# Fifty pixel tiles in place of 49: ten tiles of 416 to 508 pixels where nine of 512 stood

## What was changed

The tiles get their widths from a list. Twenty of 512 pixels come first, then ten of 508, 504, 496, 480, 464, 448, 440, 432, 420 and 416 (4,608 together, which is nine times 512), then twenty of 512. Buffers keep their size of 512; every instruction on a tile takes the tile's width of them. The diff, cut to its core (`add_bias`, `rows_in` and the last store are cut in the same way):

```diff
-TILES = B * PIX // T
+WIDTHS = [T] * 20 + [508, 504, 496, 480, 464, 448, 440, 432, 420, 416] + [T] * 20
+TILES = len(WIDTHS)
+STARTS = [sum(WIDTHS[:t]) for t in range(TILES + 1)]
...
+def tile_of(pixel):
+    return max(t for t in range(TILES) if STARTS[t] <= pixel)
...
 def first_tile(n):
-    return n * PIX // T
+    return tile_of(n * PIX)
...
-                z = z_ps[:, q % ZB]
+                z = z_ps[:, q % ZB, 0:WIDTHS[t]]
...
-                    hi, lo = x_hi[:, t % 2, j], x_lo[:, t % 2, j]
+                    hi, lo = x_hi[:, t % 2, j, 0:WIDTHS[t]], x_lo[:, t % 2, j, 0:WIDTHS[t]]
...
-                    y = y_ps[:, m]
+                    y = y_ps[:, m, 0:WIDTHS[t]]
...
-                    nc.tensor.matmul(y, w2_hi[:, e, k, ms], h_lo[:, slot], start=first, stop=False)
-                    nc.tensor.matmul(y, w2_lo[:, e, k, ms], h_hi[:, slot], start=False, stop=False)
-                    ins = nc.tensor.matmul(y, w2_hi[:, e, k, ms], h_hi[:, slot], start=False, stop=last)
+                    nc.tensor.matmul(y, w2_hi[:, e, k, ms], h_lo[:, slot, 0:WIDTHS[t]], start=first, stop=False)
+                    nc.tensor.matmul(y, w2_lo[:, e, k, ms], h_hi[:, slot, 0:WIDTHS[t]], start=False, stop=False)
+                    ins = nc.tensor.matmul(y, w2_hi[:, e, k, ms], h_hi[:, slot, 0:WIDTHS[t]], start=False, stop=last)
...
-            nc.vector.scalar_tensor_tensor(hid[:, q % HIDS], z_ps[:, q % ZB], b1_sb[:, e, k:k + 1], coef,
+            nc.vector.scalar_tensor_tensor(hid[:, q % HIDS, 0:w], z_ps[:, q % ZB, 0:w], b1_sb[:, e, k:k + 1], coef,
                                            ALU.add, ALU.mult).then_inc(scaled, 1)
...
-            nc.scalar.activation(h_hi[:, q % RING], hid[:, q % HIDS], ACT.Relu).then_inc(hhi_ready, 1)
+            w = WIDTHS[q // TILE_CHUNKS]
+            nc.scalar.activation(h_hi[:, q % RING, 0:w], hid[:, q % HIDS, 0:w], ACT.Relu).then_inc(hhi_ready, 1)
```

More of the change, by code:

```diff
@@ L33, in pieces @@
 def pieces(t):
-    parts, at = [], T * t
-    while at < T * (t + 1):
+    parts, at = [], STARTS[t]
+    while at < STARTS[t + 1]:
         b, lo = divmod(at, PIX)
-        n = min(PIX - lo, T * (t + 1) - at)
-        parts.append((b, lo, n, at - T * t))
+        n = min(PIX - lo, STARTS[t + 1] - at)
+        parts.append((b, lo, n, at - STARTS[t]))
         at += n
@@ L59, in gate_of @@
     return n if n < 2 else 1 + n // 2
+def tile_of(pixel):
+    return max(t for t in range(TILES) if STARTS[t] <= pixel)
 def first_tile(n):
-    return n * PIX // T
+    return tile_of(n * PIX)
 def last_tile(n):
-    return ((n + 1) * PIX - 1) // T
+    return tile_of((n + 1) * PIX - 1)
 def conv_moe(nc, x, gate_w, gate_b, w1, b1, w2, b2, out):
@@ L492, in scale @@
                 dve.wait_ge(rows_loaded[t % 2], 16 * (t // 2 + (1 if t % 2 else 2)))
-            coef = rows[:, t % 2, e]
+            w = WIDTHS[t]
+            coef = rows[:, t % 2, e, 0:w]
             if q >= HIDS:
@@ L497, in scale @@
                 dve.wait_ge(early_done, q + 1)
-                nc.vector.tensor_tensor(hid[:, q % HIDS], early[:, q], coef, ALU.mult).then_inc(scaled, 1)
+                nc.vector.tensor_tensor(hid[:, q % HIDS, 0:w], early[:, q, 0:w], coef, ALU.mult).then_inc(scaled, 1)
                 return
             dve.wait_ge(z_ready, q + 1)
-            nc.vector.scalar_tensor_tensor(hid[:, q % HIDS], z_ps[:, q % ZB], b1_sb[:, e, k:k + 1], coef,
+            nc.vector.scalar_tensor_tensor(hid[:, q % HIDS, 0:w], z_ps[:, q % ZB, 0:w], b1_sb[:, e, k:k + 1], coef,
                                            ALU.add, ALU.mult).then_inc(scaled, 1)
@@ L507, in split_h_hi @@
             act.wait_ge(scaled, q + 1)
-            nc.scalar.activation(h_hi[:, q % RING], hid[:, q % HIDS], ACT.Relu).then_inc(hhi_ready, 1)
+            w = WIDTHS[q // TILE_CHUNKS]
+            nc.scalar.activation(h_hi[:, q % RING, 0:w], hid[:, q % HIDS, 0:w], ACT.Relu).then_inc(hhi_ready, 1)
         def split_h_lo(dve, q):
             dve.wait_ge(hhi_ready, q + 1)
-            nc.vector.scalar_tensor_tensor(h_lo[:, q % RING], hid[:, q % HIDS], 0.0, h_hi[:, q % RING].bitcast(f32),
+            w = WIDTHS[q // TILE_CHUNKS]
+            nc.vector.scalar_tensor_tensor(h_lo[:, q % RING, 0:w], hid[:, q % HIDS, 0:w], 0.0,
+                                           h_hi[:, q % RING, 0:w].bitcast(f32),
                                            ALU.max, ALU.subtract).then_inc(hlo_ready, 1)
@@ L517, in add_bias @@
             for m in range(NJ):
-                xs = res[:, t % 2, m]
-                lk.inc(nc.vector.scalar_tensor_tensor(xs, rows[:, t % 2, E], bias_gap[:, m:m + 1], xs,
+                xs = res[:, t % 2, m, 0:WIDTHS[t]]
+                lk.inc(nc.vector.scalar_tensor_tensor(xs, rows[:, t % 2, E, 0:WIDTHS[t]], bias_gap[:, m:m + 1], xs,
                                                       ALU.mult, ALU.add))
@@ L528, in add_product @@
                     dve.wait_ge(tail_product, m + 1)
-                xs = res[:, t % 2, m]
-                nc.vector.scalar_tensor_tensor(xs, y_ps[:, m], bias01[:, 1, m:m + 1], xs,
+                xs = res[:, t % 2, m, 0:WIDTHS[t]]
+                nc.vector.scalar_tensor_tensor(xs, y_ps[:, m, 0:WIDTHS[t]], bias01[:, 1, m:m + 1], xs,
                                                ALU.add, ALU.add).then_inc(out_ready, 1)
@@ L554, in rows_in @@
                 sp.wait_ge(scaled, TILE_CHUNKS * (t - 1))
-            sp.dma_start(rows[:, t % 2], rows_dram[0:ROWS, T * t:T * (t + 1)].unsqueeze(0).to_broadcast(
-                [P, ROWS, T])).then_inc(rows_loaded[t % 2], 16)
+            sp.dma_start(rows[:, t % 2, :, 0:WIDTHS[t]], rows_dram[0:ROWS, STARTS[t]:STARTS[t + 1]].unsqueeze(
+                0).to_broadcast([P, ROWS, WIDTHS[t]])).then_inc(rows_loaded[t % 2], 16)
         def place_of(sp, n):
@@ L875, in _ @@
                 sp.wait_ge(out_ready, NJ * (TILES - 1) + m + 1)
-                sp.dma_start(out_v[B - 1][:, m, PIX - T:PIX], res[:, (TILES - 1) % 2, m]).then_inc(stored, 16)
+                sp.dma_start(out_v[B - 1][:, m, PIX - WIDTHS[-1]:PIX],
+                             res[:, (TILES - 1) % 2, m, 0:WIDTHS[-1]]).then_inc(stored, 16)
             sp.wait_ge(stored, 16 * (parts_to(TILES - 2) + NJ))
```

## What the kernel has to compute

```python
x = x + conv_ref(_gn(x), ...)      # x: (32, 384, 28, 28), _gn: 32 groups

def conv_ref(x, gate_w, gate_b, w1, b1, w2, b2):      # E = 4, HID = 384, K = 2
    scores = softmax(x_flat @ gate_w + gate_b, -1)
    top_v, top_i = top_k(scores, K)
    top_w = softmax(top_v, -1)
    wmap = top_w.T.reshape(K, b, h, w)
    present = (top_i[:, :, None] == arange(e)[None, None, :]).any(0)
    coef = einsum('ke,kbhw->ebhw', present, wmap)
    hdn = relu(einsum('bchw,edc->ebdhw', x, w1) + b1)
    y = einsum('ebdhw,eod->ebohw', hdn, w2) + b2
    return einsum('ebohw,ebhw->bohw', y, coef)
```

## Baseline

| | before |
|---|---|
| time, median of 3 (lowest to highest) | 2458.89 us (2458.67 to 2459.12) |
| span of the profiled execution | 2456.9 us |
| PE (TensorE matmul) busy | 2443.2 us, 99% |
| PEld (TensorE weight load) busy | 2012.2 us, 82% |
| DVE (VectorE) busy | 1372.8 us, 56% |
| ACT (ScalarE) busy | 462.6 us, 19% |
| granted TensorE clock | 1.00 in every stretch looked at |
| chain that ended last | PE 98%, DVE 1%, DMA 1% |

### Its profile

One profiled execution on the slowest core, in us unless ns is written; L12 is line 12 of the kernel. 1 busy time (PEld: TensorE's weight loads), 2 busy tenths in 40 slices (PEclk: granted clock), 3 DMA queues, 4 the chain that ended last, 5 costly groups with the idle time before them and its releaser, 6 DMA issues.

```text
span 2456.9 us, 27415 instructions
## 1 busy us (share of the span) xinstructions
PE 2443.2 (99%) x11368; PEld 2012.2 (82%) x11368; DVE 1372.8 (56%) x2637; ACT 462.6 (19%) x735; POOL 53.3 (2%) x36
## 2 busy tenths in 40 slices
PE   8999999999999999999999999999999999999999
PEld 6888888888888888888888888888888888888887
DVE  8755546455554656546555464555546465465443
ACT  3211111111211121111111121112111211111111
POOL 0000000000000000000000000000000000000000
PEclk9999999999999999999999999999999999999999
DMA  5222022211222113121220223112221131212210
GB/s 185 90 85 100 28 90 83 102 67 51 75 85 92 67 51 119 41 92 67 86 98 27 91 80 105 67 51 71 89 92 67 51 115 45 92 67 67 78 47 26
DMA packets 127516, 189.55 MB, mean 77 GB/s; under 512 B 16032, under 2 KB 80800, under 8 KB 127392
## 3 DMA queue, kind: packets, MB, share of 16 engines
q1 hardware_dynamic: 127392, 187.80, 22.3%
HBM read 146.03 MB, written 41.75 MB: 76 GB/s over the span
## 4 chain that ended last, share of the span: by engine, by line
PE 98%; DVE 1%; DMA 1%; ACT 0%; issue 0%; POOL 0%; SPq 0%; DVEq 0%; POOLq 0%
PE y_ps L473 16%; PE y_ps L474 16%; PE y_ps L475 16%; PE z_ps L454 16%; PE z_ps L455 16%; PE z_ps L456 16%; PE g_ps L313 1%; PE z_ps L431 0%; DMA rows<-rows_dram 0%; DMA x_raw<-in_x 0%; DMA rows_dram<-wrow 0%; PE z_ps L894 0%; POOL rstd L280 0%; DVE res L530 0%; DVE h_lo L512 0%
## 5 line engine op out<-in xcount | busy, mean ns | idle before, releaser
L501 DVE SCALAR_TENSOR_TENSOR hid<-z_ps,b_sb,rows 128x512 f32<-128x512 f32 x583 | 435.9, 748 | 871.7 <-PE z_ps L456 745.7
L508 ACT ACTIVATE h_hi<-hid 128x512 fp32r<-128x512 f32 x588 | 369.7, 631 | 1737.2 <-DVE hid L501 1731.7
L473 PE MATMUL y_ps<-h_lo,w_hi 128*128 128x512 f32 x1764 | 686.5, 389 | 0.6 <-DVE h_lo L512 0.6
L475 PE MATMUL y_ps<-h_hi,w_hi 128*128 128x512 f32 x1764 | 686.2, 389 | 0.0
L474 PE MATMUL y_ps<-h_hi,w_lo 128*128 128x512 f32 x1764 | 686.2, 389 | 0.0
L454 PE MATMUL z_ps<-x_lo,w_hi 128*128 128x512 f32 x1737 | 677.7, 390 | 0.0
L455 PE MATMUL z_ps<-x_hi,w_lo 128*128 128x512 f32 x1737 | 676.2, 389 | 0.0
L456 PE MATMUL z_ps<-x_hi,w_hi 128*128 128x512 f32 x1737 | 675.8, 389 | 0.0
L512 DVE SCALAR_TENSOR_TENSOR h_lo<-hid,h_hi 128x512 fp32r<-128x512 f32 x588 | 400.9, 682 | 2.9 <-ACT h_hi L508 2.7
L473 PEld LDWEIGHTS y_ps<-h_lo,w_hi 128*128 128x128 f32 x1764 | 331.1, 188 | 70.4 <-DVE h_lo L512 1.0
L475 PEld LDWEIGHTS y_ps<-h_hi,w_hi 128*128 128x128 f32 x1764 | 331.1, 188 | 68.9
(11 more groups left out here) (102 smaller groups left out, 322.8 us busy)
## 6 DMA issues: line engine op xcount, KB each, us to landing
rows<-rows_dram SPq DMA_DIRECT2D x48, 1280.0 KB, 8.1
x_raw<-in_x SPq DMA_DIRECT2D x62, 588.0 KB, 6.0
res<-in_x SPq DMA_DIRECT2D x18, 768.0 KB, 5.6
out<-res SPq DMA_DIRECT2D x17, 768.0 KB, 4.3
rows_dram<-w_in SPq DMA_DIRECT2D x30, 98.0 KB
w_in<-in_w SPq DMA_DIRECT2D x3, 576.0 KB, 10.6
res<-in_x SPq DMA_DIRECT2D x2, 744.0 KB, 6.6
out<-res SPq DMA_DIRECT2D x2, 744.0 KB, 4.0
```

Source lines behind the costliest of these rows:

```text
L473: nc.tensor.matmul(y, w2_hi[:, e, k, ms], h_lo[:, slot], start=first, stop=False)
L475: ins = nc.tensor.matmul(y, w2_hi[:, e, k, ms], h_hi[:, slot], start=False, stop=last)
L501: nc.vector.scalar_tensor_tensor(hid[:, q % HIDS], z_ps[:, q % ZB], b1_sb[:, e, k:k + 1], coef, ALU.add, ALU.mult).then_inc(scaled, 1)
L508: nc.scalar.activation(h_hi[:, q % RING], hid[:, q % HIDS], ACT.Relu).then_inc(hhi_ready, 1)
```

## Expected

TensorE's matmul spacing was taken to bound the kernel: columns cost the same, 216 more matmuls at 13.3 ns add 2.9 us to 2458.9 us, giving 2461.8 us, with 8 in 10 between 2459.0 and 2468.0 us.

## Measured

| | before | after |
|---|---|---|
| time, median of 5 (lowest to highest) | 2458.84 us (2458.61 to 2459.12) | 2468.01 us (2467.66 to 2468.24) |
| span of the profiled execution | 2456.9 us | 2466.2 us |
| PE busy | 2443.2 us | 2452.5 us |
| PEld busy | 2012.2 us | 2052.5 us |
| DVE busy | 1372.8 us | 1376.4 us |

A forecast was written before the change was run, and what follows sets the result against it.

The forecast's parts named there:

- TensorE bounds the stretch: Where the change acts: matmuls start every 226.7 ns without gap; VectorE, more packets and a tenth store stay off the path.
- one more tile costs 216 times 13.3 ns: Ten tiles for nine: 216 added matmuls with weight loads, columns costing what they did, +2.9 us.
- The alternative that the 32 clocks are a share of the columns' cost: Matmul spacing: the 32 clocks scale with columns, so the sum is 0 and the time 2458.9 us.
- whatever its width: Matmuls narrower than 512: each pays one clock a column plus 32 clocks (13.3 ns); 416 columns start every 186.7 ns.
- Within 0.2%: Whole kernel: time changes by no more than 0.2% either way; chance 0.68.
- The floor under narrow matmuls: Widths 448 to 416: spacing stays at load plus 13.3 ns, 201.3 ns; loses 9.0 us, time 2470.8 us.
- the strongest way to slower: Widths 448 to 416 held at 201.3 ns, adding 9.0 us to the +2.9 us: 2470.8 us.
- the milder floor of the 188 ns alone: Narrow matmuls: the weight load of 188 ns bounds the spacing; only 416 columns would lose, 0.3 us.

## Looking back

### Why the direction was right and the size too small

**What slowed the kernel.** TensorE is busy all through, and its matmuls start at a distance that is their columns at 2.4 GHz and a price beside them that differs from width to width. The change put ten tiles in place of nine at equal columns, and paid twice: for 216 more matmuls with their weight loads at the price that one of 512 columns has beside its columns (32 clocks, 13.3 ns: 2.8 us by the spacings), and for widths at which a matmul pays 36 to 44 clocks, 39 on average (6.5 us). Spacings in the trace add up to +9.3 us; the kernel went from 2458.84 to 2468.01 us, +9.2 us. A kernel with one tile more whose short tiles are 384, 384 and 256 wide paid only the first part: 2461.61 us, +2.8 us. Ten tiles of 460 and 462, with the same number of matmuls and of columns, took 2470.77 us, +12.0 us. The widths alone move the time by 9.2 us between these two.

**That TensorE bounds the stretch and nothing else comes to bound it: right.** Behind its first wait, TensorE waited 0.6 us for VectorE before and after, and VectorE still idled 878 us before its scalings. DMA, with one store and two loads more (residual and coefficients), left no wait on TensorE.

**That one more tile costs 216 times 13.3 ns: right** for the count of matmuls. The prediction read it from 226.7 ns = 512 + 32 clocks and got +2.9 us. The kernel with one tile more of 384, 384 and 256 measured +2.8 us, with spacings of 173.5 and 119.8 ns over whole tiles (160 and 106.7 ns are their columns at 2.4 GHz). So the columns do run at one a clock. The alternative that the 32 clocks are a share of the columns' cost is out, as it would give 170.0 and 113.3 ns at these widths. The Trainium skill (TensorE: Matmul & The Clock Gate, Back-to-back issue gap) gives the gap of matmuls by themselves, for N columns at the full clock, as N / 2.4 + 2.5 ns. By that figure 216 more would be an estimated 0.5 us; this trace doesn't agree, and its 13.3 ns beside the columns, each matmul with a weight load of its own, decide here.

**That the 13.3 ns hold "whatever its width": wrong, and this is the step that failed.** It was taken from one width. In the changed kernel the ten widths from 508 to 416 pay 36 to 44 clocks; 504 columns start every 226.9 ns, as slowly as 512, and 416 every 188.2 ns, not 186.7. A kernel with 54 tiles of 448 took 2512.82 us, +54 us where 32 clocks would have made it +20, with 202.7 ns from start to start in 49 of them. This term is 6.5 us by the spacings, and it is all that the forecast of 2461.8 us lacked (6.2 us). "Within 0.2%" was given 0.68, while the time rose by 0.37%. The measured 2468.01 us lies at the very end of the stated range, 2459.0 to 2468.0 us. The only mechanism that the prediction priced for such a time, the floor below, is not what raised it, so that the range reached this far is luck.

**The floor under narrow matmuls (the strongest way to slower, 2470.8 us): wrong in its cause, near in its size by luck.** It held that no matmul starts sooner than a weight load of 188 ns plus 13.3 ns after the one before, and had the loss grow from 1.3 ns at 448 to 14.7 ns at 416, 9.0 us in all. Measured, the loss beyond 13.3 ns is 3.0 ns on average over the whole ladder, 2.7 ns at 508 and 1.5 ns at 416, and 256 columns started every 120 ns with the same loads. That also rules out the milder floor of the 188 ns alone, which the prediction put at 0.3 us. The 188 ns of one load's row overlap the next load's, so the row is no bound on the spacing. The Trainium skill (TensorE: Matmul & The Clock Gate, LDWEIGHTS (loading the stationary operand)) puts a load of P columns at P / 1.2 ns, an estimated 107 ns for 128 and 53 ns for 64. The row of a load is longer, 188 and 134 ns, but the 54 ns between the two agree with that rate. The spacing of 120 ns is compatible with 107 ns, and no run here went below it to test it.

**What stays open** is why 512 pays 32 clocks and other widths from 27 to 46. Five things that the cause might have been are out:

- It is not the place in the run: in a kernel of tiles of 448, 49 of 54 pay the same, from one end to the other.
- It is not the operands or the buffers: in the changed kernel the matmuls that make the hidden chunks and those that make the outputs have the same mean within 0.5 ns at each width.
- It is not simply the length of the load. With weights of 64 columns for 128 (load rows of 134 ns for 188) the ten widths cost the same in all within 0.5 us, while 512 itself rose from 32 to 40 clocks and 508 and 432 fell to 31 and 30. The width and the weights decide it together; that edit also halved the rows that a matmul writes.
- It is not a matter of multiples of 64 or 128, since 320 pays 32, 448 pays 38 and 280 only 27.
- It is not the unevenness of the starts. At 512, 384, 320 and 256 they keep an even beat and pay 32 clocks, but 420 is as even (193 or 194 ns) and pays 44, and 280 is uneven (122 to 131 ns) and pays 27.

The starts of one width repeat in a short cycle: at 416 every four matmuls (183, 191, 189 and 191 ns), at 508 every seven, at 462 every eight (202 to 219 ns). At 512 they are 226, 227 and 227 ns over and over. No run isolated the mechanism behind these cycles.

### What to carry to other kernels

Where TensorE never waits, count matmuls, not columns alone, and measure the distance from start to start at each width before you cut tiles: in these runs 512, 384, 320 and 256 cost their columns plus 32 clocks, the widths tried from 416 to 508 cost 36 to 46, and 388, 380, 360 and 280 cost 27 to 36. A cut at 504 gains nothing over 512. Take the price of a new width from a run with that width; a single width, 512, predicted the count's part (2.9 us) and missed the width's part, which was twice as much. The row of a weight load is no bound on the spacing: divide a stretch of starts by their number.

### What the runs showed that was not expected

- Weights of 64 columns in place of 128 made matmuls of 512 slower: 230.1 ns for 226.8 ns, 2474.57 us for 2468.01 us.
- Two columns more cost 3.7 ns at 460 to 462 (208.0 to 211.7 ns), over four times their 0.8 ns at the clock.
- Matmuls of 256 columns with their own weights of 128 columns start 119.8 ns apart, though the rows of the loads are 188 ns long.
